# Router logits of a decoder layer: one wide product turned back by transposes, and the top two experts by maximum, equality and a running count

## The diff under test

The logits are no longer computed per batch. After the last batch's xT, four products with gate_w (8 columns of values, 32 with the zeros beside them) as weights and 512 tokens as the moving side fill the four 32-row groups of ps4. ScalarE copies the bank to SBUF, and four transposes, placed behind the next up-product, bring tokens back to the partitions. The top two experts were found by `max` and `max_index`, 16 of each, and by comparing indices with a table of expert numbers that was loaded. Now, twice over, a reduction takes the maximum, an equality marks its places, a scan counts the marks along the experts of each token, and the mark with count 1 is kept; between the two the first choice is lowered by 2. The seventh `hidden` stands ahead of the wait for the exponential, and the seventh Silu ahead of the exponential.

```diff
-        "expert_ids": np.tile(np.repeat(np.arange(E), NT)[None, :], (P, 1)).astype(np.float32),
...
+        lgT = vall[:, 0:4, :].rearrange("p n c -> p (n c)")
...
@@ ScalarE @@
             silu(5, 1)
             copy_xT(B - 1)
+            act.wait_ge(lg_mm, 1)
+            act.copy(lgT, ps4[:]).then_inc(lg_a, 1)
+            silu(6, 0)
             act.wait_ge(lsub_v, 1)
             act.activation(lexp, lsub, ACT.Exp).then_inc(lexp_a, 1)
-            for n in range(6, NSH * NB):
+            for n in range(7, NSH * NB):
@@ VectorE @@
+            own.step(dve.memset(fresh[:], 1.0))
+            own.step(dve.memset(fresh[:, :, 0:1], 0.0))
...
-            dve.wait_ge(lg_mm, 1)
-            lg = ps4[:, 3 * P:3 * P + NT * E].rearrange("p (n e) -> p n e", e=E)
+            dve.wait_ge(lgT_mm, 1)
+            lg = ps4[:].rearrange("p (m j c) -> p j m c", j=4, c=BH)[:, :, :, 0:E]
+            jm = lambda v: v.rearrange("p (j m) -> p j m", j=4)
             bc = lambda v: v.unsqueeze(2).to_broadcast([P, NT, E])
-            own.step(dve.tensor_reduce(lmax[:], lg, AX_X, ALU.max))
-            tt(lsub, lg, bc(lmax[:]), ALU.subtract).then_inc(lsub_v, 1)
+            own.step(dve.tensor_reduce(jm(lmax[:]), lg, AX_X, ALU.max))
+            tt(lsub.rearrange("p (j m) e -> p j m e", j=4), lg, jm(lmax[:]).unsqueeze(3).to_broadcast([P, 4, 4, E]),
+               ALU.subtract).then_inc(lsub_v, 1)
+            hidden(6, 2)
             dve.wait_ge(lexp_a, 1)
             own.step(dve.tensor_reduce(lsum[:], lexp, AX_X, ALU.add))
             own.step(dve.reciprocal(lrec[:], lsum[:]))
-            own.count(tt(score, lexp, bc(lrec[:]), ALU.mult))
-            own.wait()
-            for n in range(NT):
-                own.count(dve.max(top8[:, n, :], score[:, n, :]))
-            hidden(6, 2)
+            own.step(tt(score, lexp, bc(lrec[:]), ALU.mult))
+
+            def first_hits(k, v, one_hot):
+                flat = lambda v: v.rearrange("p n e -> p (n e)")
+                own.step(dve.tensor_reduce(top[:, k, :], v, AX_X, ALU.max))
+                own.step(tt(hit[:], v, bc(top[:, k, :]), ALU.is_equal))
+                own.step(dve.tensor_tensor_scan(flat(seen[:]), flat(fresh[:]), flat(hit[:]), 0.0, ALU.mult, ALU.add))
+                own.step(dve.scalar_tensor_tensor(out=one_hot.rearrange("p e n -> p n e"), in0=seen[:], scalar=1.0, in1=hit[:],
+                                                  op0=ALU.is_le, op1=ALU.mult))
+
+            first_hits(0, score, oh0)
             add_shared(2)
-            own.wait()
-            for n in range(NT):
-                own.count(dve.max_index(idx8[:, n, :], top8[:, n, :], score[:, n, :]))
-                if n == NT // 2:
-                    hidden(7, 3)
+            hidden(7, 3)
+            own.step(dve.scalar_tensor_tensor(out=rest[:], in0=oh0.rearrange("p e n -> p n e"), scalar=-2.0, in1=score,
+                                              op0=ALU.mult, op1=ALU.add))
+            first_hits(1, rest[:], oh1)
+            tt(ohb[:], oh0, oh1, ALU.add).then_inc(ohb_v, 1)
             hidden(routed(0, 0), 0)
-            own.step(tt(wsum[:], top8[:, :, 0], top8[:, :, 1], ALU.add))
-            own.count(dve.tensor_scalar(wsum[:], wsum[:], 1e-20, None, ALU.add))
-            dve.wait_ge(exp_ld, 16 * len(exp_loads))
-            for k in range(2):
-                own.count(dve.tensor_copy(idxf[:, k, :], idx8[:, :, k]))
-            own.wait()
-            own.count(dve.reciprocal(wrec[:], wsum[:]))
+            own.step(tt(wsum[:], top[:, 0, :], top[:, 1, :], ALU.add))
+            own.step(dve.tensor_scalar(wsum[:], wsum[:], 1e-20, None, ALU.add))
+            own.step(dve.reciprocal(wrec[:], wsum[:]))
             bn_ = lambda v: v.unsqueeze(1).to_broadcast([P, E, NT])
-            for k, one_hot in enumerate((oh0, oh1)):
-                own.step(tt(one_hot, ids[:], bn_(idxf[:, k, :]), ALU.is_equal))
-            tt(ohb[:], oh0, oh1, ALU.add).then_inc(ohb_v, 1)
             hidden(routed(0, 1), 1)
             add_shared(3)
@@ TensorE @@
                 if b >= 4:
                     pe.wait_ge(x3_a, b - 3)
-                    logits(b - 4)
...
-            def logits(b):
-                if b == 0:
-                    pe.wait_ge(exp_ld, 16 * len(exp_loads))
-                for n in range(b * TT, b * TT + TT):
-                    ins = mm(ps4[:, 3 * P + n * E:3 * P + n * E + E], xT[:, n * P:(n + 1) * P], gate_w[:, 0:E],
-                             start=True, stop=True, skip_group_check=True)
-                return ins
+            def logits():
+                for j in range(4):
+                    ins = mm(ps4[BH * j:BH * j + BH, :], gate_w[:, 0:BH], xT[:, 512 * j:512 * j + 512], start=True, stop=True)
+                ins.then_inc(lg_mm, 1)
+
+            def transpose_logits():
+                pe.wait_ge(lg_a, 1)
+                for m in range(4):
+                    ins = pe.transpose(ps4[:, m * P:(m + 1) * P], lgT[:, m * P:(m + 1) * P], ident[:])
+                ins.then_inc(lgT_mm, 1)
...
             transpose_xn3(B - 3)
-            pe.wait_ge(y_v, B)
-            logits(B - 4)
             up(3, E + 1, 1)
             pe.wait_ge(xlo_v, 3 * BLK // TT)
             up(4, E, 2)
             shared_down(1)
             transpose_xn3(B - 2)
-            logits(B - 3)
             up(5, E + 1, 2)
             transpose_xn3(B - 1)
-            logits(B - 2)
             shared_down(2, [0])
             pe.wait_ge(x3_a, B)
-            logits(B - 1).then_inc(lg_mm, 1)
+            pe.wait_ge(y_v, B)
+            logits()
             pe.wait_ge(xlo_v, B)
             up(6, E, 3)
+            transpose_logits()
             shared_down(2, [1])
             up(7, E + 1, 3)
             up(routed(0, 0), 0, 0)
```

More of the change, by code:

```diff
@@ L134, in decoder_layer @@
         pick_h, rms_r = sb("pick_h", [C, NH]), sb("rms_r", [P, C])
-        ids = sb("ids", [P, E, NT])
         minus = sb("minus", [P, TT])
@@ L190, in decoder_layer @@
         lmax, lsum, lrec = sb("lmax", [P, NT]), sb("lsum", [P, NT]), sb("lrec", [P, NT])
-        top8, idx8, idxf = sb("top8", [P, NT, 8]), sb("idx8", [P, NT, 8], U32), sb("idxf", [P, 2, NT])
+        lgT = vall[:, 0:4, :].rearrange("p n c -> p (n c)")
+        top, hit, seen, rest = sb("top", [P, 2, NT]), sb("hit", [P, NT, E]), sb("seen", [P, NT, E]), sb("rest", [P, NT, E])
+        fresh = sb("fresh", [P, NT, E])
         wsum, wrec, w2 = sb("wsum", [P, NT]), sb("wrec", [P, NT]), sb("w2", [P, 2, NT])
@@ L228, in decoder_layer @@
             sem(n) for n in ("sq_a", "var4_v", "y_v", "y2_p", "x2_p", "x3_mm", "x3_a"))
-        lg_mm, lsub_v, lexp_a, ohb_v, cnt_mm, comb_v = (sem(n) for n in ("lg_mm", "lsub_v", "lexp_a", "ohb_v", "cnt_mm", "comb_v"))
+        lg_mm, lg_a, lgT_mm, lsub_v, lexp_a, ohb_v, cnt_mm, comb_v = (sem(n) for n in ("lg_mm", "lg_a", "lgT_mm", "lsub_v", "lexp_a", "ohb_v", "cnt_mm", "comb_v"))
         gu_mm, si_a, hh_v, dn_mm, sx_v, yw_v, acc_p, fin_v = (
@@ L243, in decoder_layer @@
                       (gate_bias[:], a["gate_bias"].rearrange("r o -> (o r)").partition_broadcast(P)), (rms_r[:], a["rms"][:, 0, :]))
-        exp_loads = ((gate_w, "gate_w"), (ids, "expert_ids"), (we_g, "we_g"), (we_u, "we_u"), (we_d, "we_d"))
+        exp_loads = ((gate_w, "gate_w"), (we_g, "we_g"), (we_u, "we_u"), (we_d, "we_d"))
         tiles = lambda b: bass.ds(b * TT, TT)
@@ L1022, in _ @@
             for k in range(2):
-                own.step(tt(w2[:, k, :], top8[:, :, k], wrec[:], ALU.mult))
+                own.step(tt(w2[:, k, :], top[:, k, :], wrec[:], ALU.mult))
             for k, one_hot, weight in ((0, oh0, ow0), (1, oh1, ow1)):
```

## The computation

```
x = x + latent_attention(layernorm(x))
x = x + gated_mixing(layernorm(x), ctx)              # "mixing" below
x = x + ffn(layernorm(x))

def ffn(x):                                          # N = 2048 tokens, H = 128, E = 8 experts, K = 2
    logits = x @ gate_w.T                            # fp32
    scores = softmax(logits)
    topk_w, topk_idx = top_k(scores, K)
    topk_w = topk_w / (topk_w.sum(-1) + 1e-20)
    one_hot = one_hot(topk_idx.reshape(-1), E)
    pos_tok = (cumsum(one_hot, 0) - 1) at topk_idx
    topk_w = topk_w * (pos_tok < capacity)           # capacity 640
    y = sum over experts of comb[:, e] * (silu(x @ g_e) * (x @ u_e)) @ d_e
    shared = silu(x @ ws_gate.T) * (x @ ws_up.T) @ ws_down.T
    return y + shared
```

## Baseline

| what | value |
|---|---|
| time, median of 3 runs | 271.71 us (269.86 to 271.84) |
| the profiled execution's own time | 270.04 us |
| its span | 267.9 us |
| TensorE (PE) busy | 250.7 us, 94% |
| VectorE (DVE) busy | 196.4 us, 73% |
| ScalarE (ACT) busy | 147.3 us, 55% |
| granted TensorE clock, all 40 slices | 0.9 or more of full speed |
| chain that ended last | PE 76%, DVE 8%, ACT 7%, issue 4%, POOL 4% |
| router products (L1398) | 32 matmuls, in eight groups of four; on the chain at 155.25, 162.01, 168.03, 173.73, 181.53 and 182.87 us |
| pair of transposes (L1388) on the chain | 0.27 us at 155.59 and 168.37 |
| matmuls on TensorE with a wait near the router's steps | 0.21 us at 193.56 us, for a product of VectorE |

### One profiled run, no edit

The page is one execution under the profiler, slowest core; times in us unless marked ns, Lnnn a source line. Parts: engine busy times, 40 slices in busy tenths (PEclk is TensorE's granted clock), DMA queues, the critical chain, the costliest instruction groups (busy, mean ns, idle before and its releaser), DMA issues.

```text
span 267.9 us, 6121 instructions
## 1 busy us (share of the span) xinstructions
PE 250.7 (94%) x2096; PEld 204.8 (76%) x2097; DVE 196.4 (73%) x494; ACT 147.3 (55%) x288; POOL 115.4 (43%) x208
## 2 busy tenths in 40 slices
PE   7789999999999999999999997899999999999993
PEld 2576879797878698766667775788888888889882
DVE  3797988989898878664568983857986475656566
ACT  3267787878887786647567787457221313132320
POOL 6412414144444443621459993950015636354530
PEclk9999999999999999999999999999999999999999
DMA  5998000000000000000000000000000010010101
GB/s 153 302 293 313 2 2 1 2 1 2 0 2 0 2 0 2 0 0 2 2 2 2 2 1 2 1 0 2 0 5 0 0 42 0 0 39 0 39 0 39
DMA packets 8088, 8.46 MB, mean 32 GB/s; under 512 B 1280, under 2 KB 6784, under 8 KB 7936
## 3 DMA queue, kind: packets, MB, share of 16 engines
q1 hardware_dynamic: 8064, 8.14, 9.5%
HBM read 7.09 MB, written 1.05 MB: 30 GB/s over the span
## 4 chain that ended last, share of the span: by engine, by line
PE 76%; DVE 8%; ACT 7%; issue 4%; POOL 4%; DVEq 0%; POOLq 0%; ACTq 0%
PE ps L1479 19%; PE ps L1486 12%; PE ps L1243 8%; PE ps L1280 5%; PE ps L1267 5%; PE ps L1375 4%; PE ps L1201 3%; PE ps L1260 3%; PE ps L1273 2%; ACT s_work L531 2%; PE ps L1354 2%; PE ps L1223 2%; PE ps L1209 1%; PE ps L1341 1%; ACT decay L602 1%
## 5 line engine op out<-in xcount | busy, mean ns | idle before, releaser
L682 ACT ACTIVATE g_sub<-ps 128x512 f32<-128x512 f32 x40 | 23.9, 596 | 56.3 <-PE ps L1479 55.5
L426 POOL TENSOR_TENSOR g_exp<-g_exp 128x512 f32<-128x512 f32 x24 | 30.9, 1288 | 47.9 <-DVE g_exp L1046 46.9
L493 ACT ACTIVATE xn<-x_res,nb,rs 128x128 f32<-128x128 f32 (+1 forms) x48 | 20.5, 485 | 13.7 <-POOL nb L320 13.5
L963 DVE TENSOR_TENSOR g_sub<-ps,g_sub 128x512 f32<-128x512 f32 x20 | 13.8, 688 | 12.5 <-ACT g_sub L682 12.5
L326 POOL TENSOR_TENSOR xn_lo<-xnT,xn_hi 128x256 fp32r<-128x256 f32 x8 | 6.3, 793 | 34.2 <-ACT xnT L487 34.2
L1486 PEld LDWEIGHTS ps<-we_d_s,g_sub 128*128 128x128 f32 x160 | 19.5, 192 | 1.9 <-DVE g_sub L963 1.1
L1486 PE MATMUL ps<-we_d_s,g_sub 128*128 128x128 f32 x160 | 20.0, 276 | 0.9 <-DVE g_sub L963 0.9
L766 DVE TENSOR_TENSOR g_sub<-ps,g_max 128x1024 f32<-128x1024 f32 x16 | 19.6, 1225 | 0.5
L537 ACT COPY eT<-ps 128x1024 f32<-128x1024 f32 x16 | 15.5, 1015 | 7.6 <-PE ps L1267 7.6
L602 ACT ACTIVATE decay<-ps,giT 128x384 f32<-128x384 f32 x32 | 16.8, 580 | 4.7 <-PE ps L1344 4.5
L765 DVE TENSOR_REDUCE g_max<-ps 128x16 f32<-128x1024 f32 x16 | 19.3, 1207 | 0.0
(11 more groups left out here) (238 smaller groups left out, 670.4 us busy)
## 6 DMA issues: line engine op xcount, KB each, us to landing
ctxT_s<-in_ctxT SPq DMA_DIRECT2D x1, 1024.0 KB, 5.0
x_res<-in_x SPq DMA_DIRECT2D x1, 768.0 KB, 7.4
out<-x_res SPq DMA_DIRECT2D x3, 256.0 KB, 2.3
we_g_s<-in_we_g SPq DMA_DIRECT2D x1, 640.0 KB, 5.5
we_u_s<-in_we_u SPq DMA_DIRECT2D x1, 640.0 KB, 6.6
we_d_s<-in_we_d SPq DMA_DIRECT2D x1, 640.0 KB, 8.6
wg<-in_wgT SPq DMA_DIRECT2D x1, 512.0 KB, 3.8
qblk_s<-in_qblk SPq DMA_DIRECT2D x1, 512.0 KB, 5.3
```

What stands on the lines that cost most here:

```text
L426: pool.tensor_tensor(acc[:], acc[:] if e > 1 else yw[0][:], yw[e % 2][:], ALU.add).then_inc(acc_p, 1)
L493: ins = act.activation(xn[:, n, :], x[:, t * TT + n, :], ACT.Identity, bias=nb[:, n:n + 1], scale=rs[:, n:n + 1])
L682: act.activation(si[par][:], halves(ps0, par), ACT.Silu).then_inc(si_a, 1)
```

## A guess before measuring

The prediction took TensorE to bound the kernel around the router. Its terms, -2.1 us for removed products, +1.6 us for new products and transposes and +0.7 us for waits, summed to +0.2 us: 271.7 us, between 269.4 and 273.4.

## Measured

Change in run time: +0.62%.

| | before | changed |
|---|---|---|
| median, 16 executions each | 270.12 us | 272.42 us |
| lowest and highest | 269.72 to 272.03 | 271.38 to 273.38 |
| ratio | 1 | 1.0062, 95% interval 1.0041 to 1.0083 |
| profiled span | 267.9 us | 270.4 us |

The change made the kernel slower by 0.6%. The executions of a kernel here fall into groups by the granted clock that they record: those of the kernel before, in the series with the experiments, stand at 269.6 to 270.6 us (clock 0.998 or more) and at 271.2 to 272.1 us (0.993 or 0.994), and a median moves with the share of each group, so beside the ratios the undisturbed executions, with a clock of 0.997 or more, are given. In the table the medians are 2.3 us apart, while the ratio of 1.0062 stands for 1.7 us. The undisturbed executions of the changed kernel are six of the 16, at 271.38 to 272.22 us, median 271.8 us.

A forecast was written before the change was run, and what follows sets the result against it.

The forecast's parts named there:

- a change of +0.2 us: Whole kernel: sum of all terms, called nothing that can be measured; 85% for a result within 1%.
- a wait for hidden products: TensorE waits about 0.7 us more where VectorE's eighth and ninth hidden products stand behind longer unbroken pieces of routing.
- the softmax starts about 2 us later: Router: logits first go through the next up-product, a copy and transposes, delaying the softmax by about 2 us.
- the table loads stay at 1.28 us each: ScalarE: one 1.28 us load before the exponential and one after, the second now ahead of the eighth activation, not the seventh.
- six groups of router products on the chain: TensorE: six of eight removed groups of small router products stand on the chain that ended last; minus 2.1 us.
- the four wide products: TensorE: four new router products of 512 columns with 32-column weights, priced by the head products' 1.07 us.
- the transposes: TensorE: four added transposes cost about 0.55 us, by the 0.27 us a pair takes on the chain.
- TensorE's own work: TensorE: minus 2.1 us for removed router products, plus 1.6 us for the new wide products and transposes.
- VectorE's selection: VectorE: nine whole-tile steps at about 0.3 to 0.4 us each replace the index search and two comparisons with identifiers.
- The 1.5 us that VectorE was to win: VectorE: dropping the index search (2.2 + 1.3 + 1.2 us) and two comparisons for nine steps wins some 1.5 us.
- the expert loop: Behind the router: bound by TensorE, it carries the shift to the kernel's end unchanged.

## Afterwards

### Why the prediction was wrong

It said 271.7 us against 271.7 us before, a change of +0.2 us that can't be measured. The kernel became slower by 0.62% (0.41 to 0.83), about 1.7 us. That the measured median, 272.42 us, is still near the 271.7 us is luck: the starting value came from three executions, and over sixteen the kernel before has 270.12 us.

**The main cause: TensorE waits for `add_shared(2)` on VectorE.** `add_shared(2)` adds the product of block 2's shared experts to the tokens; the down-product of block 3's shared experts writes the bank that this addition has to read first. On VectorE the addition stands behind the softmax and the first selection. In the changed kernel VectorE takes up the logits at 185.98 us instead of 183.26 us, because they first go through the seventh up-product, ScalarE's copy and four transposes. The exponential's table load (1.28 us), which used to run while the logits were being made, now stands behind the copy and the seventh Silu, so the exponential starts at 187.46 instead of 183.91 us. The addition starts at 190.25 us instead of 186.87 us. Before, it ended 1.0 us ahead of the down-product (187.55 against 188.57 us), so about 1 us of delay was free; the delay of 3.4 us was not, and TensorE stands 1.40 us. With that one addition moved ahead of the wait for the exponential, the wait was gone and the undisturbed executions (those that recorded a clock of 0.997 or more) had a median of 270.4 us; with the addition left in its place and the early router products still done, they had 271.3 us in the same series, and those of the changed kernel 271.8 us in another. The gain is less than 1.4 us; TensorE then waits 0.5 and 0.3 us for the next hidden products. In the prediction I read through the waits of the up-products only, priced a wait for hidden products at 0.7 us, and did not follow the semaphore that lets the down-product write its bank. That step failed: it named the wrong wait, and the right one was 1.4 us long.

**The exponential's place was seen but not carried through.** The prediction said that the softmax starts about 2 us later, which was close (2.7 us), and that the table loads stay at 1.28 us each. What it missed is that a load that had been hidden now stands in the open: 3.55 us later for the exponential, not 2.7. Its operand was ready at 186.60 us, and it began at 187.46 us, behind the load. How much of the 1.4 us this 0.86 us makes was not measured apart. The Trainium skill, "ScalarE: Activation LUTs", section "What ACT_TABLE_LOAD costs", gives 1283 ns for the load; the trace agrees (1.28 us). It adds 1380 ns of drain for every switch; this trace shows none: the exponential starts 0.02 us behind its load, the load for the Silu 0.01 us behind the exponential, and the Silu 0.02 us behind that load.

**The gain on TensorE was counted in part from groups that gave nothing.** I took 2.1 us off for six groups of router products on the chain. Two of them, 0.7 us, stood ahead of a gap of 1.8 us. The profile names nothing that ends the gap, but a copy on ScalarE for which the code waits there ends 0.1 us ahead of its end in both kernels (166.12 and 166.03 us). With the two groups gone TensorE reached the gap earlier (163.62 instead of 164.41 us) and left it at about the same time (166.14 instead of 166.22 us). The other four groups gave 1.4 us, of which the four wide products took 1.0 us back. In the one profiled execution of the new products that kept its clock, which had the old selection, 0.26 us more went because a small VectorE step on the chain took 0.47 instead of 0.21 us, and the seventh up-product (the first shared expert of block 3) began 0.12 us earlier than before (183.10 instead of 183.22 us on the chain), where the prediction's terms make 1.0 us. Behind it, start to start, the transposes cost 0.44 us, and a short wait ahead of the first routed expert's up-product went, because the seventh hidden product now stands ahead of the softmax: the eighth up-product holds TensorE for 1.48 instead of 1.75 us, and the first routed one for 1.36 instead of 1.47 us, counted to 0.23 us past the start of its last matmul. The sizes of the new pieces themselves were right: 1.06 us for the four wide products against 1.07 estimated, 0.44 us for the transposes against 0.55.

**The sum with the measured terms.** -0.1 up to the seventh up-product, +0.4 for the transposes, -0.4 for the waits that went, and +1.6 for the stretch in which TensorE had no matmul ahead of the down-product (189.43 to 190.99 us, 1.4 us of it shown as idle): +1.5 us. So two terms were off: TensorE's own work, -2.1 + 1.6 = -0.5 in the prediction, came to +0.3, and the waits, +0.7 in the prediction, to +1.2. With the early products kept, the undisturbed executions stood 1.5 us above those of the kernel before (271.33 against 269.85 us). In the series of the result the distance is 1.9 us (271.8 us against 269.9 us, the median of the ten lower executions of the kernel before); the 0.4 us between them are not explained.

**A second cost, in some executions: the clock.** With the router products taken out of the mixing steps TensorE stands 2.5 us near 165 us instead of 1.8. In the profiled execution the granted clock fell from full to half there (1.00 to 0.50). Against the execution that kept its clock at the same gap, the next event that depends on that up-product came 1.3 us late (169.91 against 168.64 us), and 0.8 us of it were left at the seventh up-product (183.92 against 183.10 us). The prediction had no such term. The Trainium skill, "TensorE: Matmul & The Clock Gate", Part 1, names two levels of the clock, set by how busy the engine has been; the two levels agree with this trace (1.00 and 0.50). That the longer gap causes the loss is not shown beyond counts: with the addition moved and the early products gone, 4 of 12 executions stood in groups about 1.0 us up; with the early products kept it was 0 of 12, and 0 of 12 more with the addition in its place. Two traces show the fall at the gap. It is no certainty in an execution: in two other profiled ones with the same 2.5 us gap the clock held. My attempt to make the loss in the kernel before, by doing the early products behind the gap, failed to isolate it, since the clock fell behind the moved products instead.

**What was right.** The prediction charged nothing for VectorE's selection, and it costs nothing that can be measured: put into the kernel before by itself it measured 0.9990 (0.9961 to 1.0019). With the new products and the old selection the ratio was 1.0106 (1.0070 to 1.0142), with both 1.0062 (1.0041 to 1.0083, in another series); the intervals overlap, so that the selection gives something back is not shown, though TensorE did wait 0.7 us there for the eighth hidden product, which stood among the index searches. The 1.5 us that VectorE was to win were counted too high: the two instructions of an index search overlap, and the sixteen searches took 2.2 us from first to last without the hidden product between them, not 2.2 + 1.3 us. VectorE's busy time fell by 0.7 us (196.4 to 195.7 us). And the expert loop did carry the shift to the end unchanged: +2.5 us at 196 us, +2.5 us in the span.

**What stays open.** With the addition moved and the early products kept the undisturbed executions were still 0.3 us above those of the kernel before (270.38 against 270.04 us), and with the addition moved alone 0.6 us (270.44 against 269.85 us). The likeliest place is the waits of 0.5 and 0.3 us for VectorE's hidden products: in the traces of both kernels the chain that ended last then runs on VectorE without a break for 7.7 us, through softmax and selection up to the hidden product of the first routed expert (187.02 to 194.72 us in one, 186.18 to 193.88 us in the other). An order of VectorE with that hidden product earlier was not tried.

### What to carry to other kernels

When a chain of small steps starts later, look at everything that stands behind it in the same engine's order, and for each ask who waits for it, bank releases included; here an addition that had nothing to do with the router held up the matmuls. Then compare the delay with the slack that each of them had; here it was 1.0 us. Work taken out ahead of a wait gave nothing back here and made the gap longer (2.5 instead of 1.8 us), and some executions with the longer gap lost the clock behind it. A table load that was hidden while the engine waited for an operand (from 182.23 us, operand at 183.87 us) came into the open when a copy and a Silu were put ahead of it.

### What was not expected of the hardware

- The loss of the clock behind a gap of 2.5 us does not come in every execution: at the same gap two profiled executions fell to 0.50 for about 3 us and two stayed at 1.00. In the four profiled ones with a gap of 1.8 us none fell there.
- It fell too while TensorE was busy throughout: in the kernel before with its early router products moved behind the gap, which does 20 matmuls of 8 columns one behind the other in 2.4 us, it fell toward their end, was at 0.50 from 176 to 178 us, and the twelve wide matmuls that followed took 4.18 us on the chain instead of 2.87.
- Two traces, both of the changed kernel with the early router products still done, show a loss of the clock near 110 us (0.50 from 110 to 112 us in both), 40 us ahead of the first router product (149.78 us in the kernel before), while TensorE was busy in 0.96 or more of each microsecond from 107 us. Executions of most kernels here, the one before too, stand about 1.8 us up at a clock near 0.993 (269.85 and 271.66 us before), which fits that loss, but no trace of such an execution of the kernel before was taken; it is as much as the whole effect of the change.
